# Input normalisation: mean and variance by ScalarE's accumulator in two passes, with a new table of slots and banks

### Which function is being tuned?

```python
h = jnp.maximum(_layernorm(x, axis=-1), 0.0)       # eps 1e-5: the input normalisation
x = x + layer(h, ...)

def layer(x, ...):
    ...
    h_local = _layer_norm(elu(agg + x + gat_b), ln_local_g, ln_local_b)
    perm = jnp.argsort(deg + deg_noise, stable=True)
    y = _mamba(x[perm], ...)                       # 256 channels x 16 states, scan over the rows
    h_attn = _layer_norm(x + y[inv], ln_global_g, ln_global_b)
    gate = sigmoid(h_local @ wl.T + h_attn @ wg.T)
    h = gate * h_local + (1.0 - gate) * h_attn
    ff = relu(h @ ff1_w.T + ff1_b) @ ff2_w.T + ff2_b
    return _layer_norm(h + ff, ln2_g, ln2_b)
```

### What does the change do?

Before, VectorE forms mean and variance of each input tile (bn_stats, bn_aggr) and ScalarE makes scale and bias from them. Now ScalarE copies each tile with accum_out for the row sum, scales it to the negated mean, squares each tile with that as bias and accum_out again, and forms 1/sqrt by Ln and Exp. Both passes write their elementwise result into H0, which ap_p overwrites; the wait for H0's last reader (out1) moves to the first pass. The gather of the next inputs waits for ssq_p in place of st_p. Nearly every slot and bank in the tables is another one, and some standalone semaphore increments (`alone`) are added on GpSimd and TensorE.

```diff
-        AT_DVE = dict(st_p=-20, pick0=-6, pick1=-4, yv0=10, yv1=16, rden=3, elu=16, st_l=16, st_a=17, gm=25, st_f=29,
+        AT_DVE = dict(st_p=23, pick0=-6, pick1=-4, yv0=12, yv1=16, rden=6, elu=16, st_l=16, st_a=17, gm=25, st_f=29,
                       hh=25)
-        AT_ACT = dict(ln_p=-17, ap_p=-16, h0T0=-14, h0T1=-14, xcp0=-12, xcp1=-12, z0=-11, z1=-11, silu=-9, rd=-8,
-                      sp0=-7, sq0=-7, sp1=-5, sq1=-4, exp=15, ln_l=16, ap_l=17, hLT0=18, hLT1=18, ln_a=17, ap_a=17,
-                      hAT0=19, hAT1=19, tanh=24, f0=25, f1=26, f2=26, f3=27, ln_f=29, ap_f=30)
-        AT_POOL = dict(gx=-24, dt0=-6, dt1=1, ga=-1, loc=6, diff=24, xb=22, fg=31, fo=31, out=35, dtx0=-6, dtx1=1)
-        AT_SP = dict(rd=-7, bc=-3, st0=-3, st1=4)
-        AT_PE = dict(y0=4, y1=9, y2=13, y3=16, D0=2, D1=12)
+        AT_ACT = dict(ln_p=-19, ap_p=-17, h0T0=-14, h0T1=-14, xcp0=-12, xcp1=-12, z0=-11, z1=-9, silu=-9, rd=-8,
+                      sp0=-7, sq0=-7, sp1=-4, sq1=-4, exp=15, ln_l=17, ap_l=17, hLT0=19, hLT1=19, ln_a=18, ap_a=18,
+                      hAT0=20, hAT1=22, tanh=25, f0=25, f1=27, f2=27, f3=27, ln_f=30, ap_f=30, sq_p=-19)
+        AT_POOL = dict(gx=-30, dt0=-6, dt1=-3, ga=-9, loc=7, diff=22, xb=18, fg=32, fo=34, out=43, dtx0=-6, dtx1=1)
+        AT_SP = dict(rd=-6, bc=-4, st0=-4, st1=4)
+        AT_PE = dict(y0=5, y1=9, y2=14, y3=16, D0=1, D1=13)
...
@@ scalar engine
                 at = AT_ACT["ln_p"]
                 if due(at, s, on):
-                    cc = c - at // NG
-                    norm(cc, "p")
+                    cc, mm = c - at // NG, m - at // NG
+                    act.wait_ge(s_x, (cc + 1) * (16 * SUB))
+                    a_pe.wait(act, cc - 3, "out1")
+                    for t in range(SUB):
+                        last = nc.scalar.activation(H0[:, mm % 3, t, :], X[:, mm % 3, t, :], ACT.Copy,
+                                                    accum_out=sum_p[:, t:t + 1])
+                    a_act.done(last, "sum_p")
+                    a_act.wait(act, cc, "sum_p")
+                    a_act.done(nc.scalar.activation(nmean_p[:, :], sum_p[:, :], ACT.Copy, scale=-1.0 / D), "mean_p")
+                at = AT_ACT["sq_p"]
+                if due(at, s, on):
+                    cc, mm = c - at // NG, m - at // NG
+                    a_act.wait(act, cc, "mean_p")
+                    for t in range(SUB):
+                        last = nc.scalar.activation(H0[:, mm % 3, t, :], X[:, mm % 3, t, :], ACT.Square,
+                                                    bias=nmean_p[:, t:t + 1], accum_out=sum_p[:, t:t + 1])
+                    a_act.done(last, "ssq_p")
+                    a_act.wait(act, cc, "ssq_p")
+                    a_act.done(nc.scalar.activation(rs["p"][:, :], sum_p[:, :], ACT.Ln, scale=1.0 / D, bias=eps_c[:, :]),
+                               "ln_p")
+                    a_act.wait(act, cc, "ln_p")
+                    a_act.done(nc.scalar.activation(rs["p"][:, :], rs["p"][:, :], ACT.Exp, scale=-0.5), "rs_p")
+                    a_act.wait(act, cc, "rs_p")
+                    for t in range(SUB):
+                        last = nc.scalar.activation(nm["p"][:, t:t + 1], nmean_p[:, t:t + 1], ACT.Identity,
+                                                    scale=rs["p"][:, t:t + 1])
+                    a_act.done(last, "nm_p")
...
@@ vector engine
-                at = AT_DVE["st_p"]
-                if due(at, s, on):
-                    cc, mm = c - at // NG, m - at // NG
-                    dve.wait_ge(s_x, (cc + 1) * (16 * SUB))
-                    stats(cc, "p", lambda t: X[:, mm % 3, t, :])
```

More of the change, by code:

```diff
@@ L875, in build @@
         HLT = sb("HLT", [P, HALVES, CH])
+        sum_p = sb("sum_p", [P, SUB])
+        nmean_p = sb("nmean_p", [P, SUB])
         rden = sb("rden", [P, SUB, NH])
@@ new lines, in build @@
+        AT_POOL = dict(gx=-30, dt0=-6, dt1=-3, ga=-9, loc=7, diff=22, xb=18, fg=32, fo=34, out=43, dtx0=-6, dtx1=1)
+        AT_SP = dict(rd=-6, bc=-4, st0=-4, st1=4)
+        AT_PE = dict(y0=5, y1=9, y2=14, y3=16, D0=1, D1=13)
+        USES = dict(h0T0=(-15, 2), h0T1=(-15, 1), in0=(-14, 1), in1=(-14, 0), in2=(-11, 1), in3=(-10, 0), cv0=(-10,
+                    1), cv1=(-10, 2), dbc=(-9, 2), dt0=(-8, 2), dt1=(-5, 0), hg0=(14, 0), hg1=(14, 2), hLT0=(17, 0),
+                    hLT1=(17, 2), out0=(16, 1), out1=(16, 0), hAT0=(19, 2), hAT1=(21, 2), gate0=(22, 0), gate1=(23,
+                    1), ff1_0=(25, 1), ff1_1=(25, 0), ff1_2=(26, 1), ff1_3=(26, 2), ff2_0=(28, 2), ff2_1=(28, 1))
@@ L917, in build @@
             (AT_ACT["ln_f"], "ln_f rs_f rn_f nm_f"), (AT_ACT["ap_f"], "nr0 nr1"),
-            (AT_ACT["ln_p"], "ln_p rs_p rn_p nm_p"), (AT_ACT["ap_p"], "relu"),
+            (AT_ACT["ln_p"], "sum_p mean_p"), (AT_ACT["sq_p"], "ssq_p ln_p rs_p nm_p"), (AT_ACT["ap_p"], "relu"),
             (AT_ACT["ln_l"], "ln_l rs_l rn_l nm_l"), (AT_ACT["ap_l"], "nrL"),
@@ L930, in build @@
             (AT_DVE["yv0"], "yv0"), (AT_DVE["yv1"], "yv1"), (AT_DVE["rden"], "den rden"), (AT_DVE["st_f"], "st_f ag_f"),
-            (AT_DVE["st_p"], "st_p ag_p"), (AT_DVE["st_a"], "st_a ag_a"), (AT_DVE["elu"], "elu0 elu1"),
+            (AT_DVE["st_a"], "st_a ag_a"), (AT_DVE["elu"], "elu0 elu1"),
             (AT_DVE["st_l"], "st_l ag_l"), (AT_DVE["pick0"], "series0 pick0"), (AT_DVE["gm"], "gm0 gm1"),
@@ L948, in build @@
         c_pe = Steps(sem("c_pe"), "D0 y0 y1 D1 y2 y3")
+        READS = dict(h0T="relu", hg="relu", out="relu", cv="in1", dbc="silu1", dt="rd", hLT="nrL", hAT="nrA1",
+                     gate="hLT1")
+        READS["in"] = "h0T1"
         freed = dict(h0T0=(a_act, "h0T0"), h0T1=(a_act, "h0T1"), in0=(a_act, "in0"), in1=(a_act, "in1"),
@@ L1125, in slot @@
                     a_pool.wait(pool, cc, "fo")
+                    alone(pool)
                     a_pool.wait(pool, cc, "idx_o")
@@ L1165, in slot @@
                     cc, mm = c - at // NG, m - at // NG
-                    a_dve.wait(pool, cc - 1, "st_p")
+                    a_act.wait(pool, cc - 1, "ssq_p")
                     a_pool.wait(pool, cc - 3, "xb")
@@ L1258, in slot @@
                     a_act.wait(act, cc, "nm_p")
-                    a_pe.wait(act, cc - 3, "out1")
                     for t in range(SUB):
@@ L1421, in free_bank @@
                             steps.wait(pe, cc - k, name)
-                            return
+                            return steps.part[name]
             def slot(c, m, s, on, was):
@@ L1439, in slot @@
                     h = int(what[-1]) if what[-1].isdigit() else 0
-                    free_bank(u, c, on, was)
+                    held = free_bank(u, c, on, was)
+                    reads = READS[what.rstrip("0123").rstrip("_")] if not what.startswith("ff") else "h1"
+                    if held and held in (a_act.part.get(reads), a_dve.part.get(reads)):
+                        alone(pe)
                     rows_h = slice(2 * h, 2 * h + 2)
```

### What does the profiler show before the change?

How to read it: one execution, slowest core, us unless ns; L and a number is a source line. 1 busy time by engine, 2 the same in 40 slices (tenths; PEclk the granted TensorE clock), 3 DMA queues, 4 the chain that set the end, 5 groups by cost and what they waited for, 6 DMA issues and landing times.

```text
span 8858.5 us, 124845 instructions
## 1 busy us (share of the span) xinstructions
PE 7171.4 (81%) x26004; PEld 3706.3 (42%) x26004; DVE 8091.9 (91%) x13369; ACT 6119.3 (69%) x11880; POOL 6877.0 (78%) x4252
## 2 busy tenths in 40 slices
PE   7933388888888888888888888888888888888886
PEld 4721144444444444444444444444444444444443
DVE  8889499999999999999999999999999999999996
ACT  3510277777777777777777777777777777777775
POOL 4623488888888888888888888888888888888885
PEclk8755589999999999999999999999999999999998
DMA  7222355555555555555555555555555555555553
GB/s 296 72 22 26 68 153 162 154 157 152 151 161 154 155 155 147 162 152 158 152 149 162 154 156 153 150 160 154 156 155 147 162 153 156 154 149 161 154 155 89
DMA packets 674945, 1292.22 MB, mean 146 GB/s; under 512 B 97886, under 2 KB 112243, under 8 KB 674064
## 3 DMA queue, kind: packets, MB, share of 16 engines
q1 hardware_dynamic: 584296, 1086.78, 42.7%
q0 software_dynamic: 79968, 193.14, 8.9%
q10 hardware_dynamic: 9800, 2.99, 0.2%
HBM read 1057.38 MB, written 225.79 MB: 145 GB/s over the span
## 4 chain that ended last, share of the span: by engine, by line
PE 41%; DVE 20%; issue 14%; ACT 10%; POOL 1%; DMA 1%; DVEq 1%; ACTq 0%; SPq 0%; POOLq 0%
DVE HS L1553 11%; PE PSW L1507 8%; PE PSW L1513 8%; PE PSY L1402 4%; PE PSW L1471 4%; PE PSW L1474 4%; PE PSW L1480 4%; PE PSW L1465 4%; PE PSW L1501 2%; PE PSW L1524 2%; PE PSW L1519 2%; DVE st_f L1538 2%; DVE st_a L1538 2%; DVE LV L1602 1%; DVE st_l L1538 1%
## 5 line engine op out<-in xcount | busy, mean ns | idle before, releaser
L1089 POOL TENSOR_TENSOR DB<-DXR,BB 128x1024 f32<-128x1024 f32 x1568 | 3670.6, 2362 | 765.5 <-DVE HS L1553 378.8
L1553 DVE TENSOR_TENSOR_SCAN HS<-HS,last_h,DB 128x512 f32<-128x512 f32 x3136 | 3857.8, 1276 | 188.5 <-ACT HS L1234 109.9
L1234 ACT ACTIVATE HS<-DTR,a_rep 128x512 f32<-128x512 f32 x3136 | 2035.5, 685 | 167.3 <-DVE GS L1563 125.4
L1563 DVE TENSOR_TENSOR GS<-HS,CC 128x1024 f32<-128x1024 f32 x1568 | 1909.0, 1217 | 0.9
L1480 PE MATMUL PSW<-HAT,ff_w 128*128 128x512 f32 x1568 | 755.0, 615 | 102.1 <-ACT F L1378 93.0
L1402 PE MATMUL PSY<-GS,sel_y 128*32 128x512 f32 x6272 | 778.0, 605 | 43.9 <-issue 26.7
L1501 PE MATMUL PSW<-ident,H 128*128 128x128 f32 x784 | 192.3, 427 | 671.8 <-ACT RS L1287 601.6
L1507 PE MATMUL PSW<-H0T,in_w 128*128 128x512 f32 x1568 | 720.6, 602 | 6.2 <-ACT H0T L1296 5.4
L1495 PE MATMUL PSW<-ff_w,F 128*128 128x256 f32 x3136 | 709.3, 379 | 0.0
L1513 PE MATMUL PSW<-XCP,conv_d 128*128 128x512 f32 x1568 | 689.3, 592 | 0.0
L1495 PEld LDWEIGHTS PSW<-ff_w,F 128*128 128x128 f32 x3136 | 580.9, 190 | 70.8
(11 more groups left out here) (219 smaller groups left out, 14445.3 us busy)
## 6 DMA issues: line engine op xcount, KB each, us to landing
DTR<-dt_rows SPq DMA_DIRECT2D x1568, 256.0 KB, 3.5
DXR<-dx_rows SPq DMA_DIRECT2D x1568, 256.0 KB, 3.9
agg_table<-zeros SPq DMA_DIRECT2D x98, 520.0 KB, 8.6
dt_rows<-DT SPq DMA_DIRECT2D x196, 256.0 KB, 2.0
dx_rows<-DTX SPq DMA_DIRECT2D x196, 256.0 KB, 2.3
BB<-bc_rows SPq DMA_DIRECT2D x196, 256.0 KB, 3.8
CC<-bc_rows SPq DMA_DIRECT2D x196, 256.0 KB, 4.8
X<-in_x,idx POOLq DMA_INDIRECT x392
```

What stands on the lines that cost most here:

```text
L1089: c_pool.done(nc.gpsimd.tensor_tensor(DB[:, db_at(m1, s1), :, :], DXR[:, s1 % LDR, :].unsqueeze(1).broadcast_to([P, QN, CH]), BB[:, m1 % 2 ...
L1234: c_act.done(nc.scalar.activation(HS[:, s1 % 2, q, :], DTR[:, s1 % LDR, :], ACT.Exp, scale=a_rep[:, q, group(s1):group(s1) + 1]), f"a{q}_{ ...
L1553: c_dve.done(nc.vector.tensor_tensor_scan(hs[:, q, :], hs[:, q, :], DB[:, db_at(m, s), q, :], last_h[:, group(s), q:q + 1], ALU.mult, ALU. ...
L1563: c_dve.done(nc.vector.tensor_tensor(GS[:, gs_at(m, s), :, :], hs, CC[:, m % 2, :, :], ALU.mult), f"g{s}")
```

### How long did it take before?

| | before |
|---|---|
| time, median of 3 | 8865.19 us |
| profiled execution: its own time | 8860.56 us |
| its span | 8858.5 us |
| VectorE (DVE) busy | 8091.9 us, 91% |
| TensorE (PE) busy | 7171.4 us, 81% |
| GpSimd (POOL) busy | 6877.0 us, 78% |
| ScalarE (ACT) busy | 6119.3 us, 69% |
| mean granted TensorE clock | 0.896 |

### What did the forecast say?

The prediction took VectorE to bound the steady part, busy 940.70 of 1000 us. Its sum was 8865 - 194 (statistics) + 50 (shared slot 12) - 40 (other waits), about 8680; it predicted 8685 us, range 8580 to 8800.

### Faster or slower?

The kernel now needs 3.4% more time.

The changed kernel took 9168.65 us (median of 4 runs, 9157.27 to 9181.69) against 8867.81 us for the kernel before beside it. The ratio is 1.034, with an interval of 1.032 to 1.036: 301 us more, 3.07 us in each of the 98 chunks. The forecast was 8685 us.

The account below looks back on a forecast made before the run.

Parts of the forecast that it names:

- 194 us saved by taking the input statistics off VectorE: VectorE, whole kernel: st_p and mv_p leave it, 25.1 us of 1000, 1.98 us a chunk, 194 us over 98 chunks.
- 50 us lost in new waits: VectorE, slot 12: sp1 and sq1 now share it with pick1, perhaps half a microsecond a chunk, some 50 us.
- 40 won back by the rest of the new table: Other waits: the rest of the new table may give back about as much as the 50 us; entered as 40.
- ScalarE's burst in slot 13: ScalarE: both passes and small steps, about 7 us, before decays for slot 15's scan; VectorE needs about 10, so it fits.
- The softplus steps that share slot 12: VectorE: sp1 and sq1, now in one slot with pick1, may cost half a microsecond a chunk, some 50 us.
- The strongest way to a slower kernel: Accumulating passes cost more, decays behind slot 13 late; scan waits 2.5 us a chunk more, 8917 us; slower had chance 0.11.

### Why was the prediction wrong?

The prediction was 8685 us: 194 us saved by taking the input statistics off VectorE, 50 us lost in new waits and 40 won back by the rest of the new table. The kernel took 9168.65 us against 8867.81.

**The main cause** is one small VectorE instruction that the new table moved. It adds 1e-16 to a 128x16 tile in SBUF (the denominators of the local branch) and went from slot 3 of a chunk's 16 slots to slot 6. In slot 3 GpSimd is issuing row DMAs, one behind the other; in slot 6 it is inside a run of 2.35 us tensor instructions. The addition took 215 ns before and 3910 ns after, ending within 0.1 us of the end of GpSimd's run, and VectorE, the engine that bounds, stood still with it. Three runs show it from different sides. The changed kernel with only this step back in slot 3 took 8725.98 us, 443 us less: more than the 301 us that the change lost, so the rest of the change is a gain of 140 us. With the addition on ScalarE and the reciprocal behind it left on VectorE in slot 6 it took 8761.31 (one run). The kernel before, with only this step moved from slot 3 to 4, took 9175.47, as slow as the whole change.

Per chunk, from 1000 us of the steady part (each row's us in the 1000, divided by the chunks in them). DB is the product that GpSimd forms for the scan, the decays are what ScalarE writes for it, and the series is VectorE's step of the softplus:

| VectorE, us a chunk | before | after | after, addition in slot 3 |
|---|---|---|---|
| input statistics | 1.98 | 0 | 0 |
| the small addition | 0.22 | 3.85 | 0.16 |
| wait for DB from GpSimd | 0.04 | 2.13 | 0.88 |
| wait for ScalarE before the series | 1.22 | 1.96 | 0.77 |
| wait for the decays from ScalarE | 1.20 | 0.42 | 0.95 |
| whole chunk | 79.0 | 82.1 | 77.5 |

From before to after the five rows sum to +3.7 us; a chunk grew by 3.0. Of the 0.7 between them about 0.5 are smaller waits that shrank and 0.2 busy time of other instructions.

Point by point:

- *VectorE bounds, and the statistics cost 1.98 us a chunk there.* The rows bear it out: both instructions are gone, and with the addition in slot 3 the chunk is 1.5 us shorter and the kernel 140 us faster than before, of the 194 forecast. The 140 us are the net of the moved statistics and the rest of the new table; no run shows the 194 us by themselves.
- *The new table costs 50 us at one place and gives back 40 elsewhere.* This is the step that failed. No row stood behind the 40 us, and the slots that were looked at were ScalarE's. The moves on VectorE and GpSimd decide what runs beside what, and the addition's 215 ns in the old trace held only for its old neighbours. In place of the net 10 us lost, one of these moves cost 443 us. The new slots of the addition, of GpSimd's difference of the two branches (`diff`, beside which the addition now starts) and of GpSimd's row gather were all in the diff.
- *ScalarE's burst in slot 13 just fits.* Right with the new table: waiting for decays cost VectorE 0.42 us a chunk, less than before. The passes took 414 and 496 ns, not 588. It is no property of the burst: with the statistics moved into two hand-chosen slots and the old table otherwise kept, the waits for decays rose from 15.2 to 53.6 us of 1000, those before the series from 15.5 to 38.1, and the kernel took 9146.52 us.
- *The softplus steps that share slot 12 may cost half a microsecond a chunk.* The wait there did grow by 0.74 us, but that the size is about right is luck: with the addition back in slot 3 these steps still share slot 12, and the wait is shorter than in the old kernel (0.77 against 1.22). The growth came with the slow addition.
- *The strongest way to a slower kernel: accumulating passes dear, decays late, 8917 us.* It had the direction, but the wrong engine and a size too small: the passes were cheap and the decays not late.

GpSimd's run in slot 2 (DB, two more tensor instructions, four gathers of input rows) makes the next DB late. Moving the gathers to slot 4 in the changed kernel took away that wait of 2.1 us a chunk, but won only 48 us, as the slow addition grew to a median of 5.7 us. With the gathers and the addition both in slot 4 the kernel took 8717.15 us, 9 us less than with the addition alone in slot 3, and the intervals of the two overlap. So the two costs do not add, and most of the wait for DB is slack that other waits take.

**The page that bears on it.** The Trainium skill, in "SBUF — State Buffer", section "SBUF: two separate sides", says that VectorE and GpSimd share one pair of SBUF ports under an exclusive lock, and that a VectorE instruction in a 2-port mode and a GpSimd instruction block one another in full, for the whole of the instruction that started first. The addition agrees with it as far as it waits (3910 ns in place of 215), but the wait did not end with that instruction: it lasted through the next one too. The Trainium skill, in "VectorE: DVE Perf Modes", section "What auto-detection actually checks", has a single source and destination in SBUF among the conditions for such a mode, for instructions for which firmware enables it. The addition meets the condition. So does the reciprocal, which went from SBUF to SBUF in the same place and did not wait (240 ns); the condition alone does not tell the two apart, and no run here shows which mode either ran in. That the lock is what stops the addition was not measured apart from this.

Open: whether another form of the addition on VectorE would pass beside GpSimd, and whether the standalone increments cost anything; neither was tried.

### What carries over to other kernels?

When a schedule is changed, look for every instruction whose duration hangs on what another engine does at that moment, the small ones too: an instruction on 16 elements a partition cost 443 us here. Such a wait is booked as busy time, so compare the mean (and min/median/max) of each instruction in the two traces before reading idle times. And judge two changed slots together, as the wait for one can hide in the wait for the other.

### What did the runs show of the hardware?

- The addition (a tensor_scalar on 128x16, SBUF to SBUF) does not wait only for the one GpSimd tensor instruction that runs when it comes. GpSimd began one more behind it in the changed kernel, and two more with the gathers of input rows in slot 4 (addition from 3039.10 to 3044.81 us, GpSimd's instructions starting at 3037.80, 3040.12 and 3042.42 and ending at 3044.76), and the addition waited for them all. Its end came when GpSimd had nothing ready. Over the 98 chunks of that kernel it took 1.0 to 7.5 us. It is not without exception: in the changed kernel it was let in behind the first instruction, with the next DB right behind, in 2 of 98 chunks (at 9048.60 us it took 1.04 us, and DB ran from 9049.57).
- Beside GpSimd's indirect DMAs, with another of them behind, the same instruction took 161 to 276 ns in the kernel before. The longer ones ended with the DMA: from 3438.49 to 3438.74 us, where the DMA ends. With the statistics moved and the old table kept it reached 393 ns. Where a tensor instruction follows the last DMA at once, as in the kernel before with the addition in slot 4, it was held through DMA and tensor instructions: in 65 of 98 chunks it began 0.01 to 0.62 us before the end of that DMA and took 4.7 to 5.3 us.
- On ScalarE a 128x256 pass with the accumulator took 414 ns (copy) and 496 ns (square with a bias), against 588 to 598 ns for the Relu pass with scale and bias from SBUF. An own instruction of about 0.2 us reads the accumulator behind each pass, and it overlaps the next pass: the squares start 0.49 to 0.51 us apart.

```profile
3000.65 0.51 ACT L1274 ACTIVATE H<-X,nmean_p 128x256 f32<-128x256 f32 x1
3001.06 0.19 ACT L1274 ACTIVATION_READ_ACCUMULATOR H<-X,nmean_p 128x1 f32 x1
3001.16 0.49 ACT L1274 ACTIVATE H<-X,nmean_p 128x256 f32<-128x256 f32 x1
```
